# A recurrent block and an attention block on one core: a new order of four engines' programs

## The edit

The operations stay the same but for the preparation of a fifth group that isn't there (its load, statistics, normalization and transposes), which goes away. The loops of all four engines become lists of single steps in a new order. `r`/`a`, `c` and `f` have the meaning above; in `part_two(r, a)` r is the group in the recurrence and a the one in attention.

```diff
 # SyncE
-                load_x(g + 1)
+                if g + 1 < G:
+                    load_x(g + 1)
 # TensorE, part_one(a, c, f), from the feed-forward's key product on
-  Wfk;  Wk 0, 1;  Wfr 0, 1;  spread 0, 1;  Wfv 0, 1;  Wr 0;  spread 2;  Wr 1;  spread 3;
-  turn_hidden;  Wg 0;  spread 4;  Wg 1;  spread 5;  Q 0, 1;  spread 6;  bonus sum;  spread 7
+                    key_mix(c, 0)
+                    key_mix(c, 1)
+                    key_product(a, 0)
+                    key_product(a, 1)
                     spread(a, 0)
                     spread(a, 1)
+                    receptance(a, 0)
                     spread(a, 2)
+                    gate_mix(c, 0)
                     spread(a, 3)
+                    gate_mix(c, 1)
+                    value_mix(c, 0)
                     spread(a, 4)
+                    value_mix(c, 1)
+                    receptance(a, 1)
+                    turn_hidden(c)
                     spread(a, 5)
+                    gate_product(a, 0)
                     spread(a, 6)
                     spread(a, 7)
+                    queries(c, 0);  bonus_sum(a);  queries(c, 1)
+                    scores(c, 0)
+                    gate_product(a, 1)
+                    spread(a, 8)
+                    scores(c, 1);  scores(c, 2);  gather(a, 0);  spread(a, 9)
+                    scores(c, 3);  spread(a, 10);  turn_probs(c, 0);  scores(c, 4);  values(c, 0)
...
+                    spread(a, 11);  values(c, 2);  gather(a, 1);  turn_probs(c, 5);  values(c, 3)
 # TensorE, part_two(r, a): before, step t: scores t, turn_probs t-2, values t-3, by one loop
-                for t in range(NST + 3):
...
+                    scores(a, 8);  turn_probs(a, 6);  scores(a, 9);  values(a, 4);  turn_probs(a, 7)
+                    spread(r, 13);  gather(r, 2);  values(a, 5);  spread(r, 14);  turn_probs(a, 8)
+                    values(a, 6);  scores(a, 10);  values(a, 7);  scores(a, 11);  spread(r, 15)
...
 # VectorE, part_one
-  ... second shifts and mixes;  last_moments;  low_part;  center_states;  next_moments;
-  recur 0;  mixed 0;  recur 1;  mixed 1;  recur 2;  bonus 0;  recur 3;  bonus 1;
-  recur 4;  gate 0;  recur 5;  gate 1;  recur 6;  bonus_value 0, 1;  recur 7
+                    center_states(a)
+                    second_shift(c, 0);  second_shift(c, 1)
+                    low_part(a, 0);  low_part(a, 1)
+                    last_moments(f)
+                    next_moments(a + 1)              # only if a + 1 < G
+                    gate_shift(c, 0);  gate_shift(c, 1)
+                    recur(a, 0);  recur(a, 1);  recur(a, 2);  recur(a, 3)
+                    bonus(a, 0)
+                    mixed(c, 0);  mixed(c, 1)
+                    recur(a, 4);  recur(a, 5);  bonus(a, 1);  gate(a, 0);  recur(a, 6)
+                    bonus_value(a, 0);  recur(a, 7);  maxima(c, 0);  bonus_value(a, 1)
+                    maxima(c, 1);  maxima(c, 2);  recur(a, 8);  gate(a, 1);  recur(a, 9)
+                    maxima(c, 3);  maxima(c, 4);  averages(c, 0);  maxima(c, 5);  maxima(c, 6)
...
+                    recur(a, 13);  averages(c, 5);  maxima(c, 9)
 # ScalarE, part_one
-  value_parts;  decays;  middle parts;  first_states 0, 1;  squared 0, 1;  key rows;  norm 2 of f;
-  gate_tanh 0, 1;  receptance rows 0, 1;  ...
+                    value_part(a, 0);  value_part(a, 1);  first_states(a, 0);  middle_part(a, 0)
+                    middle_part(a, 1);  decay(a, 0);  decay(a, 1)
+                    key_rows(a)
+                    receptance_rows(a, 0)
+                    squared(c, 0);  squared(c, 1)
+                    first_states(a, 1)
+                    gate_tanh(c, 0)
...
 # GpSimd: read_state 0 to 15 and less_max 0 to 11 now stand in part_one, less_max 12 to 15 in part_two
 # VectorE's recur waits for keys and decays of its own half instead of both
+                    dve.wait_ge(a_k, g * 2 + h + 1)
+                    dve.wait_ge(a_w, g * 2 + h + 1)
-                if t == 0:
-                    dve.wait_ge(a_w, g * 2 + 2)
```

More of the change, by code:

```diff
@@ new lines, in squared, with key_rows @@
+            def squared(c, h):
+                act.wait_ge(d_mixc, c * 4 + 4)
+                act.wait_ge(p_fk, c * 2 + h + 1)
+                eng.activation(cb[:, h, :, :], b(FKB[h], "time"), ACT.Relu).then_inc(a_rk, 1)
+                act.wait_ge(a_rk, c * 2 + h + 1)
+                eng.activation(cb[:, h, :, :], cb[:, h, :, :], ACT.Square).then_inc(a_kk, 1)
+            def key_rows(a):
+                act.wait_ge(d_a, a * NST)
+                act.wait_ge(d_z, a * 2)
+                copies(a, p_k, a_k, KB, kT)
@@ L530, in part_one @@
-                    eng.activation(h1b[:, :], bank[H1[1]][0:2 * DM, 0:T // 2], ACT.Tanh).then_inc(a_h1, 1)
-                if c is not None:
[L532 to L538, removed]
+                    first_tanh(a, 0)
@@ L579, in part_one @@
[L579 to L581 removed]
+                    hidden_rows(c, 1)
                 if a is not None:
[L583 to L586, removed]
+                    silu_tanh(a, 0)
@@ new lines, in part_one @@
+                    query_copies(c, 0)
+                    query_copies(c, 1)
+                if a is not None:
+                    silu_tanh(a, 1)
+                if c is not None:
+                    exps(c, 0)
+                if a is not None and a + 1 < G:
+                    next_norm(a + 1, 0)
+                if a is not None:
+                    first_states(a, 2)
+                if c is not None:
+                    probs(c, 0)
+                    exps(c, 1)
+                    exps(c, 2)
@@ new lines, in scaled_shift @@
+            def scaled_shift(g, n):
+                j, h = XXX[n]
+                dve.wait_ge(p_xx, g * 10 + n + 1)
+                if n >= 2:
+                    mine = XXX[n - 2][0] in BY_DVE
+                    dve.wait_ge(d_xm if mine else q_xm, g * (4 if mine else 6) + added(n - 1, mine))
+                eng.scalar_tensor_tensor(tj[:, n % 2, :, :], b(n % 4, "time"), vec(f"st{j}", h), sx[:, h, :, :],
+                                         ADD, MUL).then_inc(d_tj, 1)
+                if j in BY_DVE:
+                    dve.wait_ge(d_tj, g * 10 + n + 1)
+                    dve.wait_ge(p_g, g * 2)
+                    eng.tensor_tensor(xm[j][:, h, :, :], tj[:, n % 2, :, :], xs[:, h, :, 1:L + 1], ADD).then_inc(d_xm, 1)
+                if g == 0 and n == 1:
+                    center_value_weights()
+                    dve.wait_ge(ld_one, 16)
+                    eng.tensor_copy(one[:, :, :], onef[:, :, :]).then_inc(d_one, 1)
@@ new lines, in gate_shift, with last_moments, low_part @@
+            def gate_shift(c, h):
+                dve.wait_ge(p_wo, c * 2 + 2)
+                mix(1, c, h, sq[:, h, :].rearrange("p (b l) -> p b l", l=L), cb, xc, "fr", d_mixc)
+            def last_moments(f):
+                statistics(2, f, x3, ready=d_x3)
+                moments(2, f)
+            def low_part(a, h):
+                dve.wait_ge(a_hi, a * 2 + h + 1)
+                dve.wait_ge(a_v, a * 2 + h + 1)
+                dve.wait_ge(p_rd, a * 4)
+                eng.tensor_tensor(rest[:, h, :], vT[:, h, :, :].rearrange("p b l -> p (b l)"),
+                                  part[0][:, h * T:(h + 1) * T], SUB).then_inc(d_lo, 1)
@@ new lines, in part_one @@
+                if c is not None:
+                    gate_shift(c, 0)
+                    gate_shift(c, 1)
+                if a is not None:
+                    recur(a, 0)
+                    recur(a, 1)
+                    recur(a, 2)
+                    recur(a, 3)
+                    bonus(a, 0)
+                if c is not None:
+                    mixed(c, 0)
+                    mixed(c, 1)
+                if a is not None:
+                    recur(a, 4)
+                    recur(a, 5)
+                    bonus(a, 1)
+                    gate(a, 0)
+                    recur(a, 6)
+                    bonus_value(a, 0)
+                    recur(a, 7)
@@ L897, in part_two @@
[L897 to L913 removed]
+                    recur(a, 8)
@@ new lines, in part_one @@
+                    gate(a, 1)
+                    recur(a, 9)
+                if c is not None:
+                    maxima(c, 3)
+                    maxima(c, 4)
+                    averages(c, 0)
+                    maxima(c, 5)
+                    maxima(c, 6)
+                    averages(c, 1)
+                if a is not None:
+                    recur(a, 10)
+                if c is not None:
+                    maxima(c, 7)
+                    averages(c, 2)
+                if a is not None:
+                    recur(a, 11)
@@ new lines, in part_one @@
+                if c is not None:
+                    averages(c, 3)
+                if a is not None:
+                    recur(a, 12)
+                if c is not None:
+                    maxima(c, 8)
+                    averages(c, 4)
+                if a is not None:
```

(208 more changed lines are left out.)

764 lines of the change are left out of this document (386 added, 378 removed).

## The program it belongs to

```python
# first block; x is (32, 64, 256), 32 heads of 8 channels
xa = ln(x);  sx = shifted(xa) - xa
xxx = einsum(tanh((xa + sx * maa_x) @ maa_w1), maa_w2)
xk, xw, xv, xr, xg = xa + sx * (maa_stack + xxx)          # five mixes
w = exp(-exp(time_decay + tanh(xw @ td_w1) @ td_w2))
r, k, v, g = xr @ Wr.T, xk @ Wk.T, xv @ Wv.T, silu(xg @ Wg.T)
for t in range(64):                                       # per head: state s is 8 x 8
    a = outer(k[t], v[t]);  out[t] = r[t] @ (u * a + s);  s = a + w[t] * s
x1 = x + (groupnorm(out) * g) @ Wo.T
xc = ln(x1);  sx2 = shifted(xc) - xc
h = x1 + sigmoid((xc + sx2 * fr) @ Wfr.T) * (square(relu((xc + sx2 * fk) @ Wfk.T)) @ Wfv.T)
# second block: q from h, k and v from ctx; 32 query heads, 8 key/value heads
p = softmax(q @ k.T / sqrt(8) + mask)
out = layernorm((p @ v) @ Wo + bo + h)
```

## Baseline

| | |
|---|---|
| time, median of 3 runs | 583.39 us (581.14 to 583.75) |
| profiled execution: its time, its span | 583.21 us, 581.4 us |
| mean granted TensorE clock | 0.903 |
| TensorE busy | 466.7 us (80%) |
| VectorE busy | 420.5 us (72%) |
| GpSimd busy | 257.8 us (44%) |
| ScalarE busy | 228.7 us (39%) |
| chain of waits | PE 35%, DVE 28%, issue 21%, POOL 9% |

### One profiled run, no edit

How to read it: one execution, slowest core, us unless ns; L and a number is a source line. 1 busy time by engine, 2 the same in 40 slices (tenths; PEclk the granted TensorE clock), 3 DMA queues, 4 the chain that set the end, 5 groups by cost and what they waited for, 6 DMA issues and landing times.

```text
span 581.4 us, 6784 instructions
## 1 busy us (share of the span) xinstructions
PE 466.7 (80%) x2232; PEld 292.2 (50%) x2232; DVE 420.5 (72%) x764; ACT 228.7 (39%) x405; POOL 257.8 (44%) x256
## 2 busy tenths in 40 slices
PE   1787555789969989989967999799688895869972
PEld 0233111444625777446426777346257774538961
DVE  3446985875799985975999958977999855437731
ACT  3023021417343354337424356074433533555431
POOL 1043743043286650147866630357766501254442
PEclk9868875878988999899989999999899999799975
DMA  8402000201000001101100010012000000000000
GB/s 318 172 1 55 0 5 0 73 1 37 19 0 0 2 15 46 36 2 54 72 1 0 3 60 1 36 37 80 11 2 1 1 19 36 0 37 2 1 8 30
DMA packets 9458, 18.49 MB, mean 32 GB/s; under 512 B 1328, under 2 KB 5840, under 8 KB 9424
## 3 DMA queue, kind: packets, MB, share of 16 engines
q1 hardware_dynamic: 8240, 14.56, 7.6%
q10 hardware_dynamic: 1184, 3.51, 1.5%
HBM read 12.82 MB, written 2.10 MB: 26 GB/s over the span
## 4 chain that ended last, share of the span: by engine, by line
PE 35%; DVE 28%; issue 21%; POOL 9%; ACT 5%; DMA 1%; POOLq 0%; DVEq 0%; SPq 0%; ACTq 0%
PE bank L968 8%; DVE SA L709 6%; PE bank L997 5%; POOL xm L357 5%; PE bank L1078 4%; DVE SA L704 4%; DVE xm L738 3%; PE bank L1053 3%; PE bank L1194 3%; PE bank L1038 2%; DVE xmx L865 2%; DVE nmx L743 2%; PE bank L961 2%; PE bank L1035 2%; POOL SA L351 2%
## 5 line engine op out<-in xcount | busy, mean ns | idle before, releaser
L351 POOL TENSOR_TENSOR SA<-SA,rT 128x512 f32<-128x512 f32 x64 | 92.1, 1449 | 62.9 <-DVE SA L709 56.3
L709 DVE TENSOR_TENSOR_SCAN SA<-wS,SA 128x512 f32<-128x512 f32 x64 | 91.3, 1427 | 2.5
L357 POOL TENSOR_TENSOR xm<-xm,nmx 128x512 f32<-128x512 f32 x64 | 66.7, 1042 | 48.6 <-DVE nmx L743 47.8
L1078 PE MATMUL bank<-Vd,xm 128*128 128x18 f32 x512 | 66.2, 263 | 12.5 <-DVE On L752 12.5
L1078 PEld LDWEIGHTS bank<-Vd,xm 128*128 128x128 f32 x512 | 63.9, 196 | 23.2 <-issue 22.4
L473 ACT ACTIVATE xm<-xm 128x512 f32<-128x512 f32 x64 | 40.3, 630 | 88.9 <-POOL xm L357 88.7
L1053 PE MATMUL bank<-kd,qd 128*128 128x256 f32 x256 | 68.8, 392 | 2.8 <-ACT qd L592 2.8
L335 POOL TENSOR_TENSOR xm<-tj,xs 128x512 f32<-128x512 f32 x24 | 27.7, 1175 | 96.6 <-DVE tj L689 76.2
L968 PE MATMUL bank<-xm,Wt 128*128 128x512 f32 x128 | 63.4, 624 | 3.0 <-issue 3.0
L704 DVE TENSOR_TENSOR SA<-bank,kT 128x504 f32<-128x504 f32 x64 | 42.9, 670 | 25.9 <-PE bank L1023 24.7
L738 DVE TENSOR_TENSOR xm<-bank,mt 128x512 f32<-128x512 f32 x64 | 43.4, 679 | 21.7 <-PE bank L1053 21.2
(11 more groups left out here) (130 smaller groups left out, 764.6 us busy)
## 6 DMA issues: line engine op xcount, KB each, us to landing
xt<-x SPq DMA_DIRECT2D x5, 512.0 KB, 4.1
ct<-ctxT SPq DMA_DIRECT2D x4, 512.0 KB, 3.3
hid<-x SPq DMA_DIRECT2D x4, 512.0 KB, 3.2
Wt<-wpack ACTq DMA_DIRECT2D x1, 1856.0 KB, 14.1
out<-x SPq DMA_DIRECT2D x3, 512.0 KB, 2.6
Wt<-wpack ACTq DMA_DIRECT2D x1, 1024.0 KB, 8.1
mt<-mask SPq DMA_DIRECT2D x8, 128.0 KB, 2.6
xn<-sx SPq DMA_DIRECT2D x8, 128.0 KB, 3.0
```

The lines of the kernel that those rows point to most:

```text
L351: eng.tensor_tensor(at, at, rT[:, (t // Q) % 2, :, :], MUL).then_inc(q_pr, 1)
L357: eng.tensor_tensor(dx[:, t % 2, :, :], sc[:, t % 2, :, :], nmx[:, t % 3, :].unsqueeze(2).to_broadcast([P, 8, L]), ADD).then_inc(q_dx, 1)
L709: eng.tensor_tensor_scan(at.rearrange(fl), wS[:, h, :, :].rearrange(fl), at.rearrange(fl), 0.0, MUL, ADD).then_inc(d_sc, 1)
L1078: m = mm(bank[OB][:, 18 * i:18 * i + 18], PTs[:, t % 2, 2 * i:2 * i + 2, :].rearrange("p k s -> p (k s)"), Vd[:, bb, 2 * h + i % 2, :, :]. ...
```

## Forecast, written ahead of the run

VectorE and TensorE were taken to hold the three full rounds in turn, so VectorE's first recurrence step counts. 583.4 - 10 - 2 - 1 gave about 570 us; predicted 571 us, between 557 and 586 in 8 cases of 10.

## Measured

New time over old: 0.9652, so faster.

The kernel after takes 563.98 us (median of 4 runs, 559.57 to 568.94) against 583.12 us in the same runs: a ratio of 0.9652, 95% interval 0.9556 to 0.9748. The slowest run, 568.94 us, fell into a slower state of the chip and is left out of the ratio, which takes the other three (559.57, 560.53 and 567.43 us). The profiled execution took 560.53 us, with a span of 558.6 us and a mean granted clock of 0.908; it is one of the two quickest runs, so the 22.8 us between the two spans are more than the 19.1 us between the medians.

What follows compares the result with a forecast made beforehand.

Steps and rivals of the forecast that it cites:

- 3.4 us less in each of three full rounds: Chain before recurrence step 0: spreads 0 and 1 ahead of the gate product, keys copied before squaring, save 10 us in all.
- the chain of waits shows what step 0 waits for: Before step 0: TensorE's key product, key product and gate product (3.43, 3.43, 3.45 us) run in order before the spread.
- the early start of attention and the lag of values: Scores start one step earlier, among the last projections; lagging values free TensorE from waits for averages; 1 us net.
- the start and the chain after the last recurrence stay as they are: Both ends of the kernel: no change forecast at the start or after the last recurrence.
- 2 us for the preparation of a group that isn't there: Last full round: it loses the preparation of a nonexistent group, including transposes like the 1.87 us ones; some 2 us.
- The way to end slower: Full rounds: mix behind four recurrence steps, shifts behind two statistics sets; some 5 us later each, about 588 us; slower 0.18.

## Review

### Why the prediction was right in its size and wrong in what carries it

The main cause of the faster time: step 0 of the recurrence comes earlier in each round, by 2.5, 1.5, 5.0 and 4.2 us in rounds 0 to 3, 13.2 of the 22.8 us between the profiled spans. Two chains that lead to it ended at the same moment, and both were shortened: TensorE's program, which had a 3.45 us gate product ahead of the spread, and the chain of the value parts, from the value copy over four operations and a 3.1 us transfer. The second was 9.3 us long before and 7.1 to 7.4 us after in rounds 1 to 3, 6.1 us in all. The first residual, which leads to both, comes some 1 us later in round 1 and 3.1 and 1.2 us earlier in rounds 2 and 3, 3.2 us in all. Round 0 gives 2.5 us, and 1.4 us lie between the residual and the value copy.

That both chains had to be shortened is shown by putting one thing back at a time into the kernel after, 564.0 us: 577.1 us with the gate product back ahead of the spreads, where step 0 came 2.9, 3.8 and 4.2 us later in rounds 1 to 3, and 578.1 us with ScalarE's decays back ahead of the middle value parts, where it came 2.3 to 5.8 us later in rounds 0 to 3. With the old first stage, up to the first residual, it took 569.5 us; step 0 came 3.1 us earlier in round 1 and 2.2 and 3.2 us later in rounds 2 and 3. These losses can't be added, since they bear on the same step.

Point by point:

- **Forecast: 3.4 us less in each of three full rounds, since the spreads go ahead of the gate product.** The total fits by luck: the three rounds reach step 0 by 10.7 us sooner, 10 were forecast, but they gave 1.5, 5.0 and 4.2 us, and through the parts and the residual, which the forecast didn't have. The step that failed: "That takes about 3.4 us off the chain in each of three rounds", with the spreads and the keys as the only moves. With these two moves alone, in the kernel before, the time is 601.3 us, 18 us slower. The spread's data landed at 272.7 us in the trace of before (issue 269.6, 3.1 us on the way), just as the gate product ended. With the product moved away, TensorE waits 3.54 us for the transfer and still has the product to do. In the new order, where the parts come sooner, the place of the gate product is worth what was priced: put back, it delays step 0 by 3.6 us a round. The move is needed, not enough.
- **Forecast: the chain of waits shows what step 0 waits for.** It showed one of two releasers that were less than 0.1 us apart. A product in the chain can fill a wait for a transfer. The Trainium skill, "PSUM — Partial Sum Buffer", section "Engine vs sequencer instructions", says that matrix products start and complete in program order. The traces agree: with the spread ahead, the gate product stood behind it and started 0.8 us after it, at 277.86 us, though TensorE had been free for 3.54 us.
- **Forecast: the early start of attention and the lag of values are worth about 1 us.** Small they are, as forecast; the size is not shown that finely. With attention begun after the projections and values directly behind probabilities the kernel took 565.0 us against 564.0, but in its trace step 0 to the last average takes 80.1, 82.6 and 80.2 us, against 80.0, 79.5 and 78.3 after and 79.8, 80.0 and 80.2 before.
- **Forecast: the start and the chain after the last recurrence stay as they are.** This missed. Round 0 is 3.9 us shorter, of which 2.5 come before step 0: there the decays stood ahead even of the value copies. The order of round 0 was not put back by itself. The last group alone went from 90.0 to 85.0 us, and with its old order put back it took 91.3 us in the trace (566.4 us in all).
- **Forecast: 2 us for the preparation of a group that isn't there.** The last full round is 2.0 us shorter behind step 0, but not by this alone. With the old attention order and without that preparation its last stretch, from the last recurrence step to the last average, took 21.2 us against 22.1 in the two rounds ahead of it, some 1 us; it wasn't run by itself.
- **The way to end slower, mixes and hidden rows behind four recurrence steps, did not come.** Steps 0 to 4 take 15.3 us before and 11.4 after, steps 4 to 8 take 13.2 and 17.4: the mixes are later and the recurrence sooner, for nothing in sum. The first score product comes 0.7 us later in round 1 and 3.9 and 3.1 us sooner in rounds 2 and 3, counted from the start of the round.

The forecast time, 571 us (its sum gives 570.4), is 7 us above the measured one: the start and the last group, forecast at nothing, gave 9.0 us in the traces. Of the 3.1 us by which the residual comes earlier in round 2, some 1.9 us go with the clock: in the same order of before, it was done after 22.5 us in round 2, at a mean granted clock of 0.85, and after 20.6 us in round 3, at 1.00. The 1.2 us left are the gain of round 3, where both kernels had 1.00. What stays open is why the clock fell in that stretch in one kernel and behind it in the other.

### What to carry to other kernels

Before a product is moved out of the way of a step, work out when the step's other inputs land, from the issue and the length of each transfer: where a chain shows no wait for a transfer, the product may just cover it, and moving it alone can make the kernel slower. An order of several engines is one thing: the same move (spreads ahead of a gate product) cost 18 us alone, and taking it out of the full set cost 13. Put the operations that feed a transfer ahead of others on every engine in its chain, and look for such places at the start and the end of the kernel too.

### What the runs showed of the hardware

Short waits of TensorE cost more than their length. In the kernel with the spreads moved alone it waited 3.54 us for a transfer, and the gate product behind it took 5.99 us instead of 3.62 at full rate; the granted clock was at its lower level, 1.2 instead of 2.4 GHz, from 275.8 to 282.6 us. With the decays ahead it waited 2.95 us, and the receptance product behind took 3.46 us instead of 1.88, with the lower clock from 271.5 to 274.9 us. Even a wait of 1.88 us, with the gate product ahead, was followed by a stretch at the lower clock, in which the value product's halves took 2.54 and 2.87 us. Not every fall of the clock has such a wait ahead of it in these traces. In busy time the kernels compare so, each in its profiled run:

| kernel | us | TensorE busy, us | mean clock |
|---|---|---|---|
| after | 560.5 | 461.7 | 0.908 |
| after, decays ahead | 580.1 | 472.4 | 0.888 |
| after, gate product ahead | 575.2 | 478.1 | 0.884 |
| before | 583.2 | 466.7 | 0.903 |
| before, spreads ahead alone | 601.6 | 476.6 | 0.886 |

So each of the three kernels that lost has 10 to 16 us more of TensorE busy time than the kernel it was made from, for the same products, at a lower clock. This goes some way to explain why moves of some 3 us per round cost 13 to 18 us; how much of it comes of the waits was not measured apart.

VectorE and GpSimd slow each other when both work on large tiles. In the kernel after, the 17 scans with no GpSimd instruction beside them took 1.22 us each, the 39 with over 0.6 us of GpSimd's work beside them 1.69 us on average, and the longest took 2.35 us. With the new order the mean of a scan went from 1427 to 1518 ns, and that of GpSimd's product with the receptance from 1449 to 1572 ns. The Trainium skill, "GPSIMD Engine Reference", section "Specifications", names SBUF interfaces shared with VectorE, with contention where VectorE's instruction has two SBUF inputs, as this scan has; the traces agree.
